# Softmax division moved behind the product with values, in two of the five attention stages of a four-layer transformer kernel

## The chip, the cores and the metric

The kernel runs on the 8 cores of one Trainium2 chip, one batch element to a core, with no traffic between cores. Its time is the device time of the slowest core, in microseconds (us). Three runs of the kernel before gave 518.0, 518.22 and 520.29 us; the median is 518.22 us.

## The reference

`x` is 112 tokens by 512 features for each batch element, and the context is 375 tokens by 512. Four layers follow each other: L0, L1 (two attentions, L1a and L1b, with 16 heads of 128), L2 and L3. L0, L2 and L3 have 16 heads of 32 features. Each layer ends with an MLP of 2048 hidden features. The part that the change touches is the attention of L2, and that of L3, in which queries come from `x` and keys and values from the context (L3 adds the 112 tokens of `x` to them, 487 in all):

```
scores = jnp.where(mask, scores, mask_value)
attn = jax.nn.softmax(scores, axis=-1)
out = jnp.einsum('bhqk,bhkd->bhqd', attn, v)
out = out.transpose(0, 2, 1, 3).reshape(B, LQ, D)
out = out @ cproj_w + cproj_b
```

A softmax is exp(score - max) divided by its sum over the keys. Everything is fp32, and products with large weights are made of three products of a high and a low part.

## The kernel before, in words

`make_plan` writes one ordered list of items. TensorE, ScalarE and VectorE each walk that same list and do their own share of each item in that order, so an engine that waits in one item holds all of its later items. Semaphores join the engines. Weights come by the SyncE queue into 12 slots; `place_units` gives out the slots by looking ahead in the list, counted in items.

A 16-head stage (group 9 is L2, group 10 is L3) works on four chunks c of four heads each. `wide_attention` runs over half chunks n = 0 to 7, two heads in each (c = n // 2), and puts for each n:

- `turn` n: TensorE transposes the probabilities of two heads (line 644, three tiles of keys a head in L2, four in L3) into the banks T_B and Q_B, and ScalarE copies them to `turned` (line 763).
- `warm`: products of the identity that TensorE does with no use of the result (line 576); `WARM` has their number for each place.
- `norm` n + 1: VectorE takes the reciprocal of two row sums (line 984) and scales the two rows of probabilities (line 988). TensorE's transposes wait for these rows.
- `scores` n + 3: TensorE makes six products (line 632) into two banks S_B, one a head; a bank is free when VectorE has added the mask and taken the lowest value (line 976, which also writes the row to `prob`).
- `exps` n + 2: ScalarE takes exp of two rows and adds up the row sum with it (line 822, with an accumulator read behind each).
- fillers: in L3 the two pieces of the split of the output weights (ScalarE line 763, VectorE line 903) at n = 0 and 2, and the keys of chunk 3 at n = 1.
- behind each odd n: `out` c - 1 (three products, lines 569 to 571, waiting for `attended` c - 1), `pv` c (line 665: the four heads' products with values, each into 32 partitions of PV_B, waiting for both copies of `turned`), and `attended` c: ScalarE adds the bias and writes the high part O (line 764), VectorE the low part (line 904).

After n = 7 comes `out` of chunk 3, in L2 with a product of the next stage's values (`values` 10, 1) ahead of it. Then `add` (line 1011), the norm and the MLP follow, each of which needs the one before.

Of the kernel before, what the change touches and what calls it, by code (L numbers as in the profile page):

```python
# [28 lines left out]
P = 128  # L29
# [5 lines left out]
WT = KC * GF  # L35
MU = 2048 // GF
SLOTS, KRING = 12, 5
HI, LO = 0, 1
H_ORDER = (0, 2, 1, 3)
BIG = float(np.finfo(np.float32).max)  # L40
# [40 lines left out]
for _n, _k in VECTORS:  # L81
# [2 lines left out]


WARM = {("start", 0): 34, ("norm", 7): 12, **{("norm", i): 4 for i in (0, 2, 3, 4)}, **{("h", i): 3 for i in range(8) if i not in (1, 3)},
        ("turn", 9, 0): 2, ("turn", 9, 1): 2, ("turn", 9, 2): 1, ("turn", 10, 0): 1, ("turn", 10, 1): 1, ("scores", 9): 3}


def pieces_of(unit):  # L90
# [4 lines left out]
def make_plan():  # L95
# [13 lines left out]
    def put(*items):  # L109
        plan.extend(items)  # L110
# [9 lines left out]
        return [("split " + kind, unit, piece) for piece in (0, 1)]  # L120

    def pair(kind, g, n):
        return [(kind, g, n // 2, n % 2)] if 0 <= n < 2 * GC else []

    def wide_attention(g, fillers, between=()):

        for n in range(2 * GC):
            c = n // 2
            put(*pair("turn", g, n))
            if ("turn", g, n) in WARM:  # L130
                put(("warm", "turn", g, n))
            put(*pair("norm", g, n + 1), *pair("scores", g, n + 3), *pair("exps", g, n + 2), *fillers[n])
            if n % 2 == 1:
                if c > 0:
                    put(("out", g, c - 1))
                put(("pv", g, c), ("attended", g, c))
        put(*between, ("out", g, GC - 1))

# [139 lines left out]
        LAST_READ[_u] = _item  # L278
LAST_READ[("ctx", 0)] = None
WEIGHTS = [u for u in UNITS if u[0] != "ctx"]  # L280

FIRST = {}
for _i, _item in enumerate(PLAN):
# [67 lines left out]

KV_USERS = [i for i in PLAN if i[0] in ("keys", "values")]
S_USERS = []
for _item in PLAN:
    if _item[0] == "scores":
# [19 lines left out]
def program(nc, ctx_d, xt_d, x_d, w_d, vec_d, rows_d, value_rows_d, mask_int_d, mask_bool_d, out_d):  # L377
    with ExitStack() as st:
# [3 lines left out]
        def sem(name):  # L382
# [28 lines left out]
        vec = sb("vec", [P, NV])  # L411
        ident = sb("ident", [P, P])
        vrow = sb("vrow", [8, GF])
        low, den, rden = sb("low", [P, 8]), sb("den", [P, 8]), sb("rden", [P, 8])
        stats, moments, rstd, zero, minus_half, warm = sb("stats", [P, 6]), sb("moments", [P, 2]), sb("rstd", [P, 2]), sb("zero", [P, 1]), sb("minus_half", [P, 1]), sb("warm", [P, 1])

# [14 lines left out]
        w_hi, k_hi, v_out, q_out, s_exp, t_out, o_hi, h_act, g_act, x_hi = (  # L431
            sem(n) for n in ("weights_hi", "keys_hi", "values_out", "query_out", "exps", "turned_out",
                             "attended_hi", "turned_h_low_half", "gelus", "x_hi"))
        w_split, k_split, q_hi, q_split, s_low, s_rden, s_prob, o_split, x_split = (
            sem(n) for n in ("weights_split", "keys_split", "query_hi", "query_split", "lowest", "reciprocals",
                             "probs", "attended_split", "x_split"))
# [36 lines left out]
            return v_out, N_VALUES.index(("values", g, t)) + 1  # L473

        def kv_free(item):
            return (k_split, NTH[item] + 1) if item[0] == "keys" else values_done(item[1], item[2])

        def s_free(item):
# [48 lines left out]
        @block.gpsimd  # L527
        def _(pool):
            pool.memset(raw_of(("ctx", 0))[:, 0:KC * LP].rearrange("p (k t) -> p k t", k=KC)[:, :, LC:LP], 0.0).then_inc(const, 1)
            pool.memset(zero[:], 0.0).then_inc(const, 1)  # L530
            pool.memset(ident[:], 0.0).then_inc(const, 1)
            pool.memset(minus_half[:], -0.5).then_inc(const, 1)
            pool.wait_ge(const, 4)
            pool.affine_select(out=ident[:], in_=ident[:], compare_op=ALU.not_equal, fill=1.0, base=0,
                               pattern=[[-1, P]], channel_multiplier=1).then_inc(const, 1)
            pool.dma_start(mask_i[0:LQ, 0:LC].bitcast(I32), mask_int_d.broadcast_to([LQ, LC])).then_inc(mask_i_in, 16)
            pool.wait_ge(*in_raw(("ctx", 0), 1))
            pool.dma_start(prob[0:LQ, 7, :].bitcast(U8)[:, 0:LC], mask_bool_d.broadcast_to([LQ, LC])).then_inc(mask_b_in, 16)
            pool.dma_start(value_rows[0:8, 0, :], value_rows_d[0]).then_inc(rows_in, 16)
            pool.dma_start(value_rows[0:8, 1, :], value_rows_d[1]).then_inc(rows_in, 16)  # L540
            pool.dma_start(x[0:LQ, :], x_d).then_inc(x_in, 16)
            for item in PLAN:
                if item[0] == "resid":
                    i = item[1]
                    if i == 0:
                        pool.wait_ge(x_in, 16)
                        pool.dma_start(brow[0:LQ, 0, :], rows_d[0:1, :].broadcast_to([LQ, D])).then_inc(brow_in[0], 16)
                    else:
                        pool.wait_ge(residual, i)
                    if i + 1 < len(ADDS):  # L550
                        pool.dma_start(brow[0:LQ, (i + 1) % 2, :], rows_d[i + 1:i + 2, :].broadcast_to([LQ, D])).then_inc(brow_in[(i + 1) % 2], 16)
                elif item[0] == "layernorm" and NORMS[item[1]][0] != "turn":
                    n = POWERED.index(item[1]) + 1
                    pool.wait_ge(variance, n)
                    pool.tensor_tensor(rstd[0:LQ, 0:1], rstd[0:LQ, 0:1], minus_half[0:LQ, :], ALU.pow).then_inc(powered, 1)
                elif item[0] == "norm" and item[2] == 0 and OF[item[1]].kind == "bias":

                    g = item[1]
                    pool.wait_ge(prepared, 2)
                    if g >= 2 and OF[g - 2].kind == "bias":  # L560
                        pool.wait_ge(pv_mm, NTH["attended", g - 2, GC - 1] + 1)
                    pool.dma_start(V[119:120, g % 2, 2, :], vrow[g - 1:g, :]).then_inc(vrow_in[g % 2], 16)
# [3 lines left out]
        def _(pe):  # L566
# [70 lines left out]
            def turn(item, g, c, part=None):  # L637

                L = OF[g]
                for n, j in enumerate(heads_of(item)):  # L640
                    bank_free(tq_free, (T_USERS, Q_USERS)[n], item, 1, n)
                    pe.wait_ge(s_prob, SCORE[g, c] + j + 1)
                    for t, (t0, m) in enumerate(L.tiles):
                        last = pe.transpose((T_B, Q_B)[n][0:m, t * LQ:(t + 1) * LQ], prob[0:LQ, score_row(g, SCORE[g, c] + j), t0:t0 + m], ident[0:LQ, 0:LQ])  # L644
                    last.then_inc(t_mm, 1)

            def pv(item, g, c):
                L = OF[g]
# [76 lines left out]

                pe.wait_ge((h_act, h_dve)[k // 2], 2 * i + k % 2 + 1)

            pe.wait_ge(const, 5)
            pe.wait_ge(mask_clear, 2)
            for item in PLAN:  # L730
                if item[0] == "keys":
# [6 lines left out]
                    scores(item, *item[1:])  # L738
                elif item[0] == "turn":
                    turn(item, *item[1:])  # L740
                elif item[0] == "pv":
                    pv(item, *item[1:])
                elif item[0] == "out":
# [12 lines left out]
        def _(act):  # L756
# [9 lines left out]
            def split(item, unit, piece):  # L766
                act.wait_ge(*in_raw(unit, piece))
                half = part_of(unit, piece)
                if unit[0] == "ctx":
                    act.wait_ge(const, 5)  # L770
                    ks = slice(2 * piece, 2 * piece + 2)
                    hi_of(ctx[:, HI, ks, 0:LP], raw_of(unit)[:, 0:KC * LP].rearrange("p (k t) -> p k t", k=KC)[:, ks, :]).then_inc(w_hi, 1)
                    return
# [40 lines left out]
            def exps(item, g, c, part=0):  # L814

                L = OF[g]
                for j in heads_of(item):
                    n = SCORE[g, c] + j
                    act.wait_ge(s_low, n + 1)
                    row = prob[0:LQ, score_row(g, n), 0:L.valid]  # L820
                    src = S_B[S_USERS.index(("scores", g, c, j)) % 2][0:LQ, 0:L.valid] if L.kind == "bias" else row
                    act.activation(row, src, ACT.Exp, bias=low[0:LQ, n % 8:n % 8 + 1], scale=-1.0,  # L822
                                   accum_out=den[0:LQ, n % 8:n % 8 + 1]).then_inc(s_exp, 1)

# [9 lines left out]
            def attended(item, g, c):  # L834

                L, a = OF[g], NTH[item] % 2
                at = COL[L.name + ".bv"] + 4 * L.groups.index(g) + c
                act.wait_ge(pv_mm, NTH[item] + 1)
                if NTH[item] > 1:
                    act.wait_ge(o_mm, NTH[item] - 1)  # L840
                hi_of(O[:, a, HI, :], PV_B[:, 0:LQ], bias=vec[:, at:at + 1]).then_inc(o_hi, 1)

            def turn_h(item, i):
                kind, scale, offset, _ = NORMS[i]
# [20 lines left out]
            act.dma_start(hT[:], xt_d).then_inc(xt_in, 16)  # L865
            act.dma_start(vec[:], vec_d).then_inc(vec_in, 16)
            first = True
            act.wait_ge(const, 5)
            load_table(ACT.Exp)
            for item in PLAN:  # L870
                if item[0] in ("split", "split hi"):
# [28 lines left out]
        def _(dve):  # L900
# [78 lines left out]
            def norm(item, g, c, part=0):  # L979
# [6 lines left out]
                for m in range(n, n + many):  # L986
                    row = prob[0:LQ, score_row(g, m), 0:L.valid]
                    dve.tensor_scalar(row, row, rden[0:LQ, m % 8:m % 8 + 1], None, ALU.mult).then_inc(s_prob, 1)  # L988

            def attended(item, g, c):  # L990
                L, a = OF[g], NTH[item] % 2
                at = COL[L.name + ".bv"] + 4 * L.groups.index(g) + c
                dve.wait_ge(o_hi, NTH[item] + 1)
                lo_of(O[:, a, LO, :], PV_B[:, 0:LQ], O[:, a, HI, :], bias=vec[:, at:at + 1]).then_inc(o_split, 1)

            def resid(item, i):

# [70 lines left out]
            for item in PLAN:  # L1068
# [17 lines left out]
                    scores(item, *item[1:])  # L1086
                elif item[0] == "norm":
                    norm(item, *item[1:])
                elif item[0] == "attended":
                    attended(item, *item[1:])  # L1090
                elif item[0] == "resid":
# [88 lines left out]
```

## Time and profile before

The profiled execution took 516.9 us, with a span of 514.9 us on its slowest core.

| what | value |
|---|---|
| median of 3 runs | 518.22 us |
| profiled execution, its own time | 516.9 us |
| span of the slowest core, and its granted TensorE clock | 514.9 us, 0.996 |
| TensorE busy | 497.1 us, 97% |
| VectorE busy | 309.0 us, 60% |
| ScalarE busy | 293.2 us, 57% |
| chain that ended last, TensorE's share | 75% |

The busy share is an average over stages. PE is TensorE's products, PEld its weight loads, DVE VectorE, ACT ScalarE, POOL GpSimd. In a timeline the duration of a product has a modelled end; when the next one starts tells better what it took.

### The profile page before, as it was taken

What the parts mean: (1) busy time and instruction counts of PE and PEld (TensorE: products, weight loads), DVE (VectorE), ACT (ScalarE), POOL (GpSimd) and SP (SyncE); (2) the same over time, 40 slices, a digit from 0 to 9 for tenths busy, and PEclk for the clock granted to TensorE, in tenths of its full rate; (3) what the DMA queues carried; (4) which work ended last, traced back from release to release, by engine and by line L of the source; (5) the groups of instructions that cost most, each with busy time, mean ns of one, the idle gap of its engine ahead of it and who ended that gap; (6) DMA issues with size and microseconds to landing.
All of it is one profiled execution on the core that took longest, in us unless ns stands there. A gap on an engine that the chain in (4) does not pass through costs nothing.

```text
span 514.9 us, 9173 instructions; the slowest of 8 cores (512.0 to 514.9 us)
## 1 busy us (share of the span) xinstructions
PE 497.1 (97%) x3404; PEld 430.9 (84%) x3404; DVE 309.0 (60%) x684; ACT 293.2 (57%) x640; POOL 17.2 (3%) x38
## 2 busy tenths in 40 slices
PE   7899999999989999999999999999999998999897
PEld 7767789889979899989989999888887797876785
DVE  2486834854765646855565656637577365388372
ACT  3357745744655656745564646636749465279371
POOL 2100000010000000010000000000000100000000
PEclk9899999999999999999999999999999999999999
DMA  7996238789400816472090734858991089930000
GB/s 201 314 344 201 83 109 262 191 245 321 138 0 3 250 75 191 152 234 99 13 303 12 205 123 147 263 181 204 321 323 71 18 217 294 293 116 2 2 1 18
DMA packets 24394, 84.21 MB, mean 164 GB/s; under 512 B 3040, under 2 KB 3824, under 8 KB 24352
## 3 DMA queue, kind: packets, MB, share of 16 engines
q1 hardware_dynamic: 22848, 80.70, 50.8%
q0 software_dynamic: 1216, 2.55, 1.9%
q8 instruction: 29, 0.48, 0.4%
q10 hardware_dynamic: 288, 0.37, 0.3%
q14 instruction: 13, 0.11, 0.1%
HBM read 83.37 MB, written 0.23 MB: 162 GB/s over the span
## 4 chain that ended last, share of the span: by engine, by line
PE 75%; issue 15%; DVE 5%; ACT 3%; DMA 2%; POOL 0%; SPq 0%; POOLq 0%; ACTq 0%
PE bank L569 15%; PE bank L571 14%; PE bank L570 14%; PE bank L698 8%; PE bank L616 7%; PE bank L632 5%; PE bank L644 4%; PE bank L657 4%; DVE wsp L903 2%; DMA raw<-ctx_t 2%; PE bank L576 1%; ACT wsp L763 1%; PE bank L665 1%; ACT prob L822 1%; PE bank L686 1%
## 5 line engine op out<-in xcount | busy, mean ns | idle before, releaser
L903 DVE TENSOR_TENSOR wsp<-raw,wsp 128x1024 fp32r<-128x1024 f32 (+1 forms) x100 | 117.6, 1201 | 31.7 <-ACT wsp L763 31.5
L763 ACT ACTIVATE wsp<-raw 128x1024 fp32r<-128x1024 f32 (+1 forms) x100 | 100.7, 1041 | 8.4 <-PE bank L571 8.4
L569 PE MATMUL bank<-ctx,wsp 128*128 128x376 f32 (+1 forms) x176 | 64.6, 367 | 2.9 <-DVE wsp L903 2.9
L571 PE MATMUL bank<-ctx,wsp 128*128 128x376 f32 (+1 forms) x176 | 60.8, 346 | 0.0
L570 PE MATMUL bank<-ctx,wsp 128*128 128x376 f32 (+1 forms) x176 | 60.8, 345 | 0.0
L698 PEld LDWEIGHTS bank<-hT,raw 128*128 128x128 f32 x512 | 58.8, 192 | 0.9
L698 PE MATMUL bank<-hT,raw 128*128 128x112 f32 x512 | 58.9, 275 | 0.0
L569 PE MATMUL bank<-wsp,ctx 128*128 128x512 f32 (+3 forms) x140 | 57.4, 410 | 0.8 <-DVE wsp L903 0.8
L571 PE MATMUL bank<-wsp,ctx 128*128 128x512 f32 (+3 forms) x140 | 55.2, 395 | 0.0
L570 PE MATMUL bank<-wsp,ctx 128*128 128x512 f32 (+3 forms) x140 | 55.0, 393 | 0.0
L763 ACT ACTIVATE V<-bank 128x512 f32<-128x512 f32 (+3 forms) x35 | 20.9, 597 | 47.1 <-PE bank L571 47.0
L632 PE MATMUL bank<-K,Q 32*112 32x488 f32 (+2 forms) x240 | 45.5, 374 | 0.9 <-issue 0.8
L616 PE MATMUL bank<-hT,raw 128*128 128x112 f32 x352 | 41.0, 275 | 0.0
L616 PEld LDWEIGHTS bank<-hT,raw 128*128 128x128 f32 x352 | 40.3, 192 | 0.2
L569 PEld LDWEIGHTS bank<-ctx,wsp 128*128 128x128 f32 x176 | 33.5, 190 | 6.2 <-DVE ctx L903 3.0
L644 PE MATMUL bank<-ident,prob 112*128 112x112 f32 (+3 forms) x272 | 36.4, 263 | 1.9 <-DVE prob L988 1.2
L904 DVE SCALAR_TENSOR_TENSOR K<-bank,vec,K 128x375 fp32r<-128x375 f32 (+2 forms) x44 | 27.5, 624 | 15.2 <-ACT K L764 15.2
L822 ACT ACTIVATE prob<-prob,low 112x488 f32<-112x488 f32 (+1 forms) x48 | 31.8, 671 | 7.6 <-DVE low L976 7.6
L644 PEld LDWEIGHTS bank<-ident,prob 112*128 112x128 f32 (+3 forms) x272 | 29.4, 142 | 8.0 <-issue 4.2
L632 PEld LDWEIGHTS bank<-K,Q 32*112 32x112 f32 (+1 forms) x240 | 27.4, 172 | 9.1 <-issue 3.0
L571 PEld LDWEIGHTS bank<-ctx,wsp 128*128 128x128 f32 x176 | 33.5, 191 | 1.2
L570 PEld LDWEIGHTS bank<-ctx,wsp 128*128 128x128 f32 x176 | 33.6, 191 | 1.0
(96 smaller groups left out, 762.5 us busy)
## 6 DMA issues: line engine op xcount, KB each, us to landing
raw<-weights SPq DMA_DIRECT2D x150, 512.0 KB, 8.2
brow<-bias_rows POOLq DMA_DIRECT2D x9, 224.0 KB, 7.3
raw<-weights SPq DMA_DIRECT2D x4, 256.0 KB, 10.1
raw<-ctx_t SPq DMA_DIRECT2D x2, 375.0 KB, 8.0
hT<-x_t ACTq DMA_DIRECT2D x1, 224.0 KB, 5.9
x<-x_rows POOLq DMA_DIRECT2D x1, 224.0 KB, 8.4
out<-x SPq DMA_DIRECT2D x1, 224.0 KB, 2.3
mask_i<-mask_int POOLq DMA_DIRECT2D x1, 164.1 KB, 9.6
```

The source lines that it names most:

```text
L569: pe.matmul(out, lhs(HI), rhs(HI), start=start, stop=False)
L570: pe.matmul(out, lhs(HI), rhs(LO), start=False, stop=False)
L571: return pe.matmul(out, lhs(LO), rhs(HI), start=False, stop=stop)
L616: last = pe.matmul(half_bank((T_B, Q_B), c), w[:, k, c * P:(c + 1) * P], hT[:, k, :], start=k == H_ORDER[0], stop=k == H_ORDER[-1])
L632: last = pe.matmul(S_B[S_USERS.index(user) % 2][0:LQ, 0:L.cols], Q[r, a, c * LQ:(c + 1) * LQ], K[r, slot, b, 0:L.cols], start=(a, b) == (H ...
L644: last = pe.transpose((T_B, Q_B)[n][0:m, t * LQ:(t + 1) * LQ], prob[0:LQ, score_row(g, SCORE[g, c] + j), t0:t0 + m], ident[0:LQ, 0:LQ])
L657: last = pe.matmul(PV_B[:, 0:LQ], V[0:m, g % 2, t, c * P:(c + 1) * P], PT[0:m, CHUNK[g, c] % 2, t * LQ:(t + 1) * LQ], start=t == 0, stop=t ...
L698: last = pe.matmul(b[:, c * LQ:(c + 1) * LQ], w[:, k, c * P:(c + 1) * P], hT[:, k, :], start=k == H_ORDER[0], stop=k == H_ORDER[-1])
L763: return act.activation(dst, src, ACT.Copy, scale=scale)
L822: act.activation(row, src, ACT.Exp, bias=low[0:LQ, n % 8:n % 8 + 1], scale=-1.0, accum_out=den[0:LQ, n % 8:n % 8 + 1]).then_inc(s_exp, 1)
L903: return dve.tensor_tensor(dst, src, hi.bitcast(F32), ALU.subtract)
L904: return dve.scalar_tensor_tensor(dst, src, bias, hi.bitcast(F32), ALU.add, ALU.subtract)
```

## The change

In L2 and L3 (`DIVIDED_LATER`) the `norm` items are gone, and exp no longer adds up a row sum. The transposes wait for exp. A new item `sums` stands ahead of each `pv`: products of a 128 x 32 tile of ones with the transposed probabilities give, for each head, its row sums on the head's 32 partitions, in one of the two banks of keys and values. VectorE inverts them, multiplies the product with values by them into `attn`, and ScalarE and VectorE make the high and low part from `attn`. Three products of the warm-ups are left out.

```
+DIVIDED_LATER = (9, 10)
-        ("turn", 9, 0): 2, ("turn", 9, 1): 2, ("turn", 9, 2): 1, ("turn", 10, 0): 1, ("turn", 10, 1): 1, ("scores", 9): 3}
+        ("turn", 9, 0): 2, ("turn", 9, 1): 1, ("turn", 10, 0): 1, ("scores", 9): 3}
...
     def pair(kind, g, n):
+        if kind == "norm" and g in DIVIDED_LATER:
+            return []
...
                     put(("out", g, c - 1))
+                if g in DIVIDED_LATER:
+                    put(("sums", g, c))
                 put(("pv", g, c), ("attended", g, c))
...
-KV_USERS = [i for i in PLAN if i[0] in ("keys", "values")]
+KV_USERS = [i for i in PLAN if i[0] in ("keys", "values", "sums")]
...
 (TensorE)
-                    pe.wait_ge(s_prob, SCORE[g, c] + j + 1)
+                    pe.wait_ge(s_exp if g in DIVIDED_LATER else s_prob, SCORE[g, c] + j + 1)
...
+            def sums(item, g, c):
+                L = OF[g]
+                bank_free(kv_free, KV_USERS, item, 2)
+                b = KV_B[KV_USERS.index(item) % 2]
+                pe.wait_ge(*turn_done(("turn", g, c, 1)))
+                for t, (_, m) in enumerate(L.tiles):
+                    for j in range(L.nh):
+                        last = pe.matmul(b[j * L.dh:(j + 1) * L.dh, 0:LQ], ones[0:m, :], turned[0:m, j, t * LQ:(t + 1) * LQ],
+                                         start=t == 0, stop=t == len(L.tiles) - 1)
+                last.then_inc(sum_mm, 1)
...
 (ScalarE)
+                    if g in DIVIDED_LATER:
+                        act.activation(row, src, ACT.Exp, bias=low[0:LQ, n % 8:n % 8 + 1], scale=-1.0).then_inc(s_exp, 1)
+                        continue
...
-                act.wait_ge(pv_mm, NTH[item] + 1)
+                if g in DIVIDED_LATER:
+                    act.wait_ge(divided, DIVISIONS.index(item) + 1)
+                else:
+                    act.wait_ge(pv_mm, NTH[item] + 1)
...
-                hi_of(O[:, a, HI, :], PV_B[:, 0:LQ], bias=vec[:, at:at + 1]).then_inc(o_hi, 1)
+                hi_of(O[:, a, HI, :], attn[:] if g in DIVIDED_LATER else PV_B[:, 0:LQ], bias=vec[:, at:at + 1]).then_inc(o_hi, 1)
...
 (VectorE)
+            def sums(item, g, c):
+                dve.wait_ge(sum_mm, NTH[item] + 1)
+                dve.reciprocal(rsum[:], KV_B[KV_USERS.index(item) % 2][:, 0:LQ]).then_inc(inverted, 1)
...
+                if g in DIVIDED_LATER:
+                    dve.wait_ge(pv_mm, NTH[item] + 1)
+                    dve.wait_ge(inverted, NTH["sums", g, c] + 1)
+                    dve.tensor_tensor(attn[:], PV_B[:, 0:LQ], rsum[:], ALU.mult).then_inc(divided, 1)
                 dve.wait_ge(o_hi, NTH[item] + 1)
-                lo_of(O[:, a, LO, :], PV_B[:, 0:LQ], O[:, a, HI, :], bias=vec[:, at:at + 1]).then_inc(o_split, 1)
+                lo_of(O[:, a, LO, :], attn[:] if g in DIVIDED_LATER else PV_B[:, 0:LQ], O[:, a, HI, :], bias=vec[:, at:at + 1]).then_inc(o_split, 1)
```

GpSimd fills the tile of ones at the start, which raises the count of constants that the other engines wait for from 5 to 6.

## Rows read from the trace of the kernel before

**Rows 1.** The page: busy time, and the chain that ended last by engine.

```profile
PE 497.1 (97%) x3404; PEld 430.9 (84%) x3404; DVE 309.0 (60%) x684; ACT 293.2 (57%) x640; POOL 17.2 (3%) x38
PE 75%; issue 15%; DVE 5%; ACT 3%; DMA 2%; POOL 0%; SPq 0%; POOLq 0%; ACTq 0%
```

**Rows 2.** Windows of L2, L3: us; busy PE, PEld, DVE, ACT, POOL; clock, DMA share, GB/s.

```profile
384.75:402.21 17.46, 16.34 (x194) 12.00 (x193) 12.60 (x48) 14.10 (x45) 0.00 (x0) 1.00 0.22 84
456.13:478.42 22.29, 21.43 (x216) 15.23 (x216) 17.69 (x51) 19.71 (x48) 0.00 (x0) 1.00 0.15 49
```

**Rows 3.** Chain of waits through L2 and just behind: start, us, what.

```profile
395.76 1.17 ACT prob L822 x4
399.50 0.43 DVE prob L988
400.06 0.81 PE bank L644 x6
```

**Rows 4.** Timeline, L2: start, us, engine, line, out<-in, count, [idle before <-releaser].

```profile
388.54 0.54 PEld L665 LDWEIGHTS bank<-turned,V 128*32 128x32 f32 x24 [0.26 <-issue]
389.26 0.64 PEld L644 LDWEIGHTS bank<-ident,prob 112*128 112x128 f32 x6 [0.17 <-issue]
389.40 0.35 ACT L764 ACTIVATE O<-bank,vec 128x112 fp32r<-128x112 f32 x1 [0.23 <-PE bank L665]
389.81 0.79 ACT L763 ACTIVATE turned<-bank 128x336 f32<-128x336 f32 x2
389.81 0.30 PEld L576 LDWEIGHTS bank<-ident 128*128 128x128 f32 x2
390.24 0.44 PEld L632 LDWEIGHTS bank<-K,Q 32*112 32x112 f32 x6
392.11 0.44 PEld L632 LDWEIGHTS bank<-K,Q 32*112 32x112 f32 x5 [0.24 <-DVE low L976]
393.69 0.54 PEld L665 LDWEIGHTS bank<-turned,V 128*32 128x32 f32 x24 [0.38 <-issue]
```

**Rows 5.** Timeline, L3: a DVE stretch, then the last chunk's end.

```profile
469.27 0.16 DVE L984 RECIPROCAL rden<-den 112x2 f32<-112x2 f32 x1
470.24 0.66 DVE L976 CUSTOM_DVE_ANT_0 prob<-bank,mask_i 112x488 f32<-112x488 f32 x1
476.76 0.96 PE L644 MATMUL bank<-ident,prob 112*128 112x112 f32 x8 [0.70 <-ACT turned L763]
478.42 0.77 PEld L665 LDWEIGHTS bank<-turned,V 128*32 128x32 f32 x32 [0.45 <-issue]
479.49 0.35 ACT L764 ACTIVATE O<-bank,vec 128x112 fp32r<-128x112 f32 x1 [1.14 <-PE bank L665]
480.33 0.17 PEld L569 LDWEIGHTS bank<-wsp,O 128*112 128x112 f32 x1 [1.14 <-issue]
```

**Rows 6.** Groups by shape, DVE, whole span: line, operation, shapes, count, busy, mean ns.

```profile
L904 DVE SCALAR_TENSOR_TENSOR O<-bank,vec,O 128x112 fp32r<-128x112 f32 x44 | 14.5, 330 | 21.1 <-ACT O L764 20.9
L903 DVE TENSOR_TENSOR Q<-prob,Q 128x112 fp32r<-128x112 f32 x44 | 12.1, 275 | 1.5
L988 DVE TENSOR_SCALAR prob<-prob,rden 112x375 f32<-112x375 f32 x16 | 5.9, 411 | 0.3
L984 DVE RECIPROCAL rden<-den 112x1 f32<-112x1 f32 x32 | 5.2, 163 | 22.8 <-ACT prob L822 22.8
L984 DVE RECIPROCAL rden<-den 112x2 f32<-112x2 f32 x24 | 3.8, 156 | 0.0
L1026 DVE TENSOR_SCALAR rstd<-moments 112x1 f32<-112x1 f32 x5 | 0.8, 154 | 0.2
```

**Rows 7.** Timeline, ACT: one exp of L2, its accumulator read, the next exp.

```profile
385.98 0.61 ACT L822 ACTIVATE prob<-prob,low 112x375 f32<-112x375 f32 x1
386.48 0.20 ACT L822 ACTIVATION_READ_ACCUMULATOR prob<-prob,low 112x1 f32 x1
386.57 0.60 ACT L822 ACTIVATE prob<-prob,low 112x375 f32<-112x375 f32 x1
```

More of the change, by code:

```diff
@@ L280 @@
 WEIGHTS = [u for u in UNITS if u[0] != "ctx"]
+DIVISIONS = [i for i in PLAN if i[0] == "attended" and i[1] in DIVIDED_LATER]
 FIRST = {}
@@ L413, in program @@
         vrow = sb("vrow", [8, GF])
+        ones, attn, rsum = sb("ones", [P, 32]), sb("attn", [P, LQ]), sb("rsum", [P, LQ])
         low, den, rden = sb("low", [P, 8]), sb("den", [P, 8]), sb("rden", [P, 8])
@@ L433, in program @@
                              "attended_hi", "turned_h_low_half", "gelus", "x_hi"))
+        sum_mm, inverted, divided = sem("sums_mm"), sem("sums_inverted"), sem("attended_divided")
         w_split, k_split, q_hi, q_split, s_low, s_rden, s_prob, o_split, x_split = (
@@ L475, in kv_free @@
         def kv_free(item):
+            if item[0] == "sums":
+                return inverted, NTH[item] + 1
             return (k_split, NTH[item] + 1) if item[0] == "keys" else values_done(item[1], item[2])
@@ L532, in _ @@
             pool.memset(minus_half[:], -0.5).then_inc(const, 1)
-            pool.wait_ge(const, 4)
+            pool.memset(ones[:], 1.0).then_inc(const, 1)
+            pool.wait_ge(const, 5)
             pool.affine_select(out=ident[:], in_=ident[:], compare_op=ALU.not_equal, fill=1.0, base=0,
@@ L726, in h_ready @@
                 pe.wait_ge((h_act, h_dve)[k // 2], 2 * i + k % 2 + 1)
-            pe.wait_ge(const, 5)
+            pe.wait_ge(const, 6)
             pe.wait_ge(mask_clear, 2)
@@ L740, in _ @@
                     turn(item, *item[1:])
+                elif item[0] == "sums":
+                    sums(item, *item[1:])
                 elif item[0] == "pv":
@@ L769, in split @@
                 if unit[0] == "ctx":
-                    act.wait_ge(const, 5)
+                    act.wait_ge(const, 6)
                     ks = slice(2 * piece, 2 * piece + 2)
@@ L867, in _ @@
             first = True
-            act.wait_ge(const, 5)
+            act.wait_ge(const, 6)
             load_table(ACT.Exp)
@@ L1088, in _ @@
                     norm(item, *item[1:])
+                elif item[0] == "sums":
+                    sums(item, *item[1:])
                 elif item[0] == "attended":
```

## The prediction

> **What bounds the kernel now.** I read the page first. TensorE is busy 97% of the span, and it holds 75% of the chain that ended last, with another 15% of issue time [rows 1]. Then the two stretches that change, by windows: in L2's attention (384.75 to 402.21) TensorE is busy 16.34 of 17.46 us and in L3's (456.13 to 478.42) 21.43 of 22.29, at clock 1.00, while VectorE has 12.60 and 17.69, ScalarE 14.10 and 19.71 [rows 2]. So TensorE has 1.1 and 0.9 us of idle time in them, the others far more. The chain of waits through L2 shows where TensorE is not the bound: in the third chunk it runs over exp on ScalarE (1.17 us for a pair, behind the copies of `turned`), and ahead of the last turn over the scaling, 0.43 us on VectorE, from where the transposes start at 400.06 [rows 3]. L3's last turn waits the same way, 0.70 us [rows 5]. Elsewhere in the chunks the chain stays on TensorE, whose scores products wait at most for a bank that VectorE reads (0.24 us at 392.11) [rows 4]: a ring of scores and lowest values that the change leaves as it is.
>
> I then followed the timeline of each chunk, kept every order of the list, and put in the new durations. The parts below are what came out.
>
> **Products of ones (added).** They have the shapes of `pv`: the same 32 columns, the same 112 queries, three or four tiles for four heads. `pv` takes 24 instructions in 0.54 us in L2 [rows 4] and 32 in 0.77 us in L3 [rows 5]. Four chunks of each: 4 x 0.54 + 4 x 0.77 = 5.2 us. They stand between `out` and `pv` in TensorE's order, wait for the same copies of `turned` as `pv`, and so can't fill the time in which TensorE waits for these. All of it is on the path: the next turn, scores and everything behind start later. Of the two issue gaps around `pv` (0.38 ahead at 393.69, 0.17 behind at 389.26) [rows 4] I add none, since both products have one tile shape. The Trainium skill (TensorEngine Tiling (Array Packing), Key Properties) says that changing the tiling mode drains the engine, while a change of tile does not; by that too `sums` next to `pv` is free of a gap, and a gap of 0.38 for each would come to 3.0 us more.
>
> **Warm-ups (removed).** Two instructions take 0.30 us of issue [rows 4] and another two some 0.23. The one behind turn 2 of L2 stands on the path: scores follow at 390.24 where transposes alone would let them start at 390.00, so -0.24. The other two stand where scores wait for a bank anyway, and give -0.1 together. Sum -0.35. Ends for the three: 0 and -0.7.
>
> **Scalings (removed).** VectorE loses, for each pair, a reciprocal of 0.16 and two scalings of 0.41 [rows 6], some 0.93 us with gaps, 16 times. Most of it lies beside TensorE. It shows in three places. The last turn of each stage waited for it (0.83 us in L2, from the chain's 399.50 to 400.06, and 0.70 in L3 [rows 3, 5]), but it then waits for the bank that the copy of turn 6 must leave. That copy is now late itself (next part), so of 1.5 us only 0.4 is won. In L3, VectorE comes to the lowest values of chunk 3 at 470.24 only, 0.97 us after it began on the row ahead of them at 469.27 [rows 5]; with a split and the later sums in the same place this gives 0.6 back. At L3's start the first lowest values come earlier, -0.15. Sum -1.15.
>
> **Exp without sums.** The accumulator read starts 0.50 after its exp and the next exp 0.09 after that (385.98, 386.48, 386.57) [rows 7]. So each of 32 exps gives 0.09 on ScalarE, 0.37 a chunk. It is used up by the next part.
>
> **The longer way behind `pv` (added).** Before, ScalarE wrote O 0.85 us after `pv` began (388.54 to 389.40), and the copies of the next turn followed at 389.81 [rows 4], just when their transposes were ready. Now VectorE multiplies first. I take 0.28 for 128 x 112 (0.275 for two SBUF operands, 0.33 for the three-operand form from PSUM [rows 6]) and 0.05 for the semaphore. The reciprocal of the sums starts some 0.5 ahead of `pv`'s end. A reciprocal of 1 element takes 163 ns, of 2 elements 156, and a TENSOR_SCALAR of one element 154 [rows 6]. From 1 to 2 elements it gets no longer, so I take one element a beat as elsewhere on VectorE, 0.28 us, hidden beside `pv`. The upper bound takes the 9 ns by which the one-element form exceeds TENSOR_SCALAR as a price for each element: 112 x 9 + 150 = 1.16 us. What is queued: on ScalarE the copies of the next turn stand behind O, and come 0.33 later than their transposes allow; on VectorE the next lowest values stand behind O's low part, but their scores need longer than that. ScalarE's lateness delays the last bank of `turned` in the third chunk of both stages, and there `sums` waits for it 0.2 (L2) and 0.5 us (L3): +0.7. At the end, L2 has a product with values (12 matmuls of 512 columns) ahead of the last `out`, which hides the 0.33. L3 has none: from `pv` to `out` it is 1.91 us now (478.42 to 480.33) [rows 5], and 0.33 more, +0.35.
>
> The Trainium skill (VectorE: DVE Perf Modes, the hardware budget) has the reciprocal as an iterated divide "on slices 0-1 with a repeat count of 8". Read as eight beats an element this would be some 0.95 us for 112, an estimate; read as a chain through the pipe, one beat. The trace's 163 and 156 ns for 1 and 2 elements speak for the second reading.
>
> **Sum.** 5.2 - 0.35 - 1.15 + 0.7 + 0.35 = +4.75 us, about 1.7 of it in L2 and 3.0 in L3. Between the stages each MLP needs what is ahead of it, so nothing absorbs L2's part. The profiled execution's 516.9 us (span 514.9 and 2.0 around it) becomes 521.6. It lies 1.3 us under the median of the runs; on the median, 518.2 + 4.7 = 522.9 us.
>
> **Rivals.**
>
> (A) Slow reciprocal. If it takes near 1.1 us, the multiply no longer finds it ready: it comes 0.4 to 0.75 later in each chunk, VectorE's next lowest values with it, and the copies of the next turn. By the same walk +1.1 in L2 and +1.3 in L3, and at the tail 0.2 of that. Time 518.2 + 7.2 = 525.4. For it: the page's sentence and the 9 ns. Against it: 2 elements cost no more than 1.
>
> (B) ScalarE and VectorE are the real pace. The lighter side then carries: the two last-turn waits give 1.5, exp without sums 32 x 0.09 = 2.9, warm-ups 0.7, while `sums` falls into time in which TensorE is waiting. Only the tail's 0.35 is added: -4.7, so 513.5 us, faster. It decides if TensorE's products are in truth shorter than they are drawn, so that its 1.1 and 0.9 us of idle time [rows 2] are too small. For it: ScalarE's pair of exps in the chain [rows 3]. Against it: the windows, and that `sums` waits for the last copy.
>
> (C) Half of that. The relief covers most of the products of ones, as DVE's order is freed in every chunk and not in one: 4.7 less some 3.5, so 519.4, no change that could be told (a measurement of this kernel tells 0.5%, 2.6 us).
>
> (D) Slots. The list has eight items fewer in these stages, and `place_units` looks ahead in items; a weight may be asked for later and TensorE wait for it. In the stretches here DMA is at 0.22 and 0.15 of its time [rows 2], so there is room; a late 512 KB piece would cost a few us: 526.
>
> **How the numbers follow.** My forecast 0.58, (A) 0.14, (B) 0.08, (C) 0.15, (D) 0.05. The forecast's own range is 520.9 to 524.7: ends of the warm-ups, half of the gains at the last turns, a gap of 0.1 a chunk. The range for 8 in 10 takes in most of (A) and of (C): 519.3 to 526.0. Faster by over 0.5% (under 515.6): 0.08. Within: (C) and the low edge of the forecast, 0.19. Slower (over 520.8): 0.73.
>
> **What would show it.** In the trace after, `sums` should take 0.54 us of weight loads in L2 and 0.77 in L3, `pv` start right behind; the stretch from turn 0 to the end of the last `pv` should grow by about 1.7 us in L2 and 2.7 in L3. The reciprocal of 128 x 112 should be near 0.28 and the multiply's start be set by `pv`, not by it; exps should follow each other 0.50 apart in L2. L3's `pv` to `out` should be 2.25. I am wrong if the first turns of chunks 1 to 3 start less than 0.3 us later each than before, relative to the turn two earlier, or if the reciprocal is over 0.6 us.

## The result

The changed kernel takes 525.46 us (median of 4 runs, 524.91 to 527.81) beside 518.12 us of the kernel before (4 runs, 518.0 to 520.29) in the same session: a ratio of 1.0141, with a 95% interval of 1.0112 to 1.0170. It is slower by 7.3 us. The profiled execution took 524.91 us. In some executions of any of these kernels the cores of one die were granted a lower clock and took some per cent longer; times and ratios in this document are of the others.

The page of the kernel after, its busy times and its chain by engine:

```profile
PE 501.8 (96%) x3622; PEld 435.8 (83%) x3622; DVE 304.7 (58%) x652; ACT 290.8 (56%) x608; POOL 17.3 (3%) x39
PE 73%; issue 15%; DVE 5%; ACT 3%; DMA 2%; POOL 0%; SPq 0%; DVEq 0%; POOLq 0%; ACTq 0%
```

TensorE has 4.7 us more of work than in [rows 1]; VectorE has 4.3 us less, ScalarE 2.4 less. What the lighter engines gave back did not make up for it.

**Where the time went.** Each stage ends with an `add` on VectorE, and from one add to the next a stage takes the same time on every core, to 0.1 us (save for three kernels, on cores of their own, where it took longer: one core each of e1_copy and e4_broadcast, and e9_sums_ahead_of_out; the last two come up again below). So the timeline of these adds tells where a difference is. Here are the medians over the 8 cores of each profile, in us (each number is the time between two starts of `add`; the last column is both stages less those of before):

```
kernel                 to 1st add  MLP0   L1a     L1b    MLP1   L2     MLP2   L3     MLP3   L2+L3
before                 77.17       30.30  113.09  115.84 32.71  35.38  30.68  44.64  30.16   0
after                  78.31       30.30  113.08  115.83 32.71  37.87  30.67  48.70  30.16  +6.55
e1_copy                77.05       30.29  113.09  115.85 32.71  37.10  30.69  47.34  30.16  +4.42
e2_copy_one_tile       77.03       30.29  113.10  115.85 32.70  35.54  30.68  46.01  30.16  +1.53
e3_no_division         78.50       30.30  113.09  115.85 32.71  34.40  30.68  43.67  30.16  -1.95
e4_broadcast           77.62       30.29  113.10  115.84 32.71  35.48  30.69  46.12  30.16  +1.58
e5_warm_back           77.83       30.28  113.09  115.85 32.71  38.12  30.68  48.71  30.16  +6.81
e7_multiply_only       77.85       30.29  113.10  115.85 32.71  34.72  30.68  44.77  30.16  -0.53
e8_norm_early          77.77       30.28  113.08  115.83 32.70  34.88  30.67  44.21  30.16  -0.93
e9_sums_ahead_of_out   77.81       30.29  113.10  115.85 32.71  39.71  30.68  52.37  30.16 +12.06
e10_out_warm           78.70       30.30  113.11  115.85 32.70  40.48  30.68  50.83  30.16 +11.29
```

L2 takes 2.49 us more, L3 4.06 more, and nothing else in between changes by over 0.03. Only the way to the first add differs freely, from 75.7 to 81.4 us over cores and kernels, the stretch in which the first weights arrive; the slowest core had 78.8 before and 80.0 after, which is the rest of the 7.8 us by which the two profiled spans differ. Of the kernels that start as the changed one does, e1_copy and e2_copy_one_tile have 77.05 and 77.03 here, no more than the kernel before, so the change to the start does not show in it.

The groups of the kernel after for the new lines (line, engine, operation, names, shapes, count, busy us, mean ns):

```profile
L1023 DVE RECIPROCAL rsum<-bank 128x112 f32<-128x112 f32 x8 | 6.8, 855 | 10.3 <-PE bank L666 10.3
L1031 DVE TENSOR_TENSOR attn<-bank,rsum 128x112 f32<-128x112 f32 x8 | 2.2, 275 | 0.8
```

The reciprocal of 128 x 112 takes 855 ns, three times what was forecast. The multiply takes 275 ns, as it was taken from [rows 6]. The timeline of the kernel after in L2's second chunk (start, us, engine, line, as in [rows 4]):

```profile
395.28 0.54 PEld L666 LDWEIGHTS bank<-turned,ones 128*32 128x32 f32 x24 [0.38 <-issue]
395.79 0.61 PEld L688 LDWEIGHTS bank<-turned,V 128*32 128x32 f32 x24
396.14 0.86 DVE L1023 RECIPROCAL rsum<-bank 128x112 f32<-128x112 f32 x1 [0.76 <-PE bank L666]
396.58 0.64 PEld L655 LDWEIGHTS bank<-ident,prob 112*128 112x128 f32 x6 [0.17 <-issue]
397.10 0.28 DVE L1031 TENSOR_TENSOR attn<-bank,rsum 128x112 f32<-128x112 f32 x1
397.41 0.39 ACT L789 ACTIVATE O<-attn,vec 128x112 fp32r<-128x112 f32 x1 [1.72 <-DVE attn L1031]
397.70 0.77 ACT L788 ACTIVATE turned<-bank 128x336 f32<-128x336 f32 x2
397.83 0.34 DVE L935 SCALAR_TENSOR_TENSOR O<-attn,vec,O 128x112 fp32r<-128x112 f32 x1 [0.46 <-ACT O L789]
398.12 0.55 DVE L1007 CUSTOM_DVE_ANT_0 prob<-bank,mask_b 112x375 f32<-112x375 f32 x1
398.19 0.68 PEld L655 LDWEIGHTS bank<-ident,prob 112*128 112x128 f32 x6 [0.43 <-ACT turned L788]
```

The products of ones take 0.54 us, `pv` follows with no gap, and the next turn starts at 396.58. But the multiply stands behind the reciprocal's end (397.00), not behind `pv`. So ScalarE idles 1.72 us until 397.41, the copies of the turn begin 1.1 us after its transposes began, where it was 0.55 in [rows 4], and the turn after it waits for a bank (0.43 us at 398.19). L3's end in the kernel after:

```profile
485.66 0.83 PEld L688 LDWEIGHTS bank<-turned,V 128*32 128x32 f32 x32
486.02 0.86 DVE L1023 RECIPROCAL rsum<-bank 128x112 f32<-128x112 f32 x1 [2.92 <-PE bank L666]
486.98 0.28 DVE L1031 TENSOR_TENSOR attn<-bank,rsum 128x112 f32<-128x112 f32 x1
487.29 0.39 ACT L789 ACTIVATE O<-attn,vec 128x112 fp32r<-128x112 f32 x1 [2.45 <-DVE attn L1031]
488.16 0.17 PEld L580 LDWEIGHTS bank<-wsp,O 128*112 128x112 f32 x1 [1.67 <-issue]
```

From `pv` to `out` it is 2.50 us, beside 1.91 in [rows 5].

### The profile page after: what moved, and what is told of

Same layout as the page of the kernel before. It is cut to its first block, busy times and chain, and to the rows that moved or that the text cites. A ratio compares the mean times of both kernels' runs of the same rounds, so it can differ in the third digit from the quotient of the medians.

```text
span 522.7 us, 9562 instructions; the slowest of 8 cores (519.9 to 522.7 us)
## 1 busy us (share of the span) xinstructions
PE 501.8 (96%) x3622; PEld 435.8 (83%) x3622; DVE 304.7 (58%) x652; ACT 290.8 (56%) x608; POOL 17.3 (3%) x39
## 4 chain that ended last, share of the span: by engine, by line
PE 73%; issue 15%; DVE 5%; ACT 3%; DMA 2%; POOL 0%; SPq 0%; DVEq 0%; POOLq 0%; ACTq 0%
PE bank L580 15%; PE bank L582 14%; PE bank L581 14%; PE bank L721 8%; PE bank L627 7%; PE bank L643 5%; PE bank L680 4%; PE bank L655 3%; DMA raw<-weights 2%; DVE wsp L934 2%; ACT wsp L788 1%; PE bank L587 1%; PE bank L688 1%; PE bank L709 1%; DVE rsum L1023 0%
## 5 line engine op out<-in xcount | busy, mean ns | idle before, releaser
L893 ACT ACTIVATE prob<-bank,vec 128x112 f32<-128x112 f32 x64 | 17.5, 361 | 29.3 <-PE bank L721 29.3
```

Of the source, the lines that this page charges most:

```text
L893: last = act.activation(gelu[:, u % 2, c * LQ:(c + 1) * LQ], b[:, c * LQ:(c + 1) * LQ], function, bias=vec[:, at:at + 1])
```

## The experiments

The numbers of the table are from one execution of each kernel. The theory (P): the products of ones are wholly on TensorE's path, the longer way behind `pv` adds some, and the slow reciprocal some more; the relief of VectorE and ScalarE gives little. The rivals: (Q) the slow reciprocal is the main cost; (B) the relief is large, and something else eats it.

**A copy for the reciprocal (e1_copy).**

```
-dve.reciprocal(rsum[:], KV_B[...][:, 0:LQ]).then_inc(inverted, 1)
+dve.tensor_copy(rsum[:], KV_B[...][:, 0:LQ]).then_inc(inverted, 1)
```

> The changed kernel with a copy in place of the reciprocal of the row sums (the division by the sums is so left undone). In the changed kernel the reciprocal of 128 x 112 takes 0.855 us and the multiply starts 0.1 us behind its end. Theory P (the products of ones are all on TensorE's path, and the slow reciprocal adds a smaller part on top): a copy takes some 0.27 us and hides beside the product with values; by the walk through the chunks this takes 0.8 us from L2 and 1.1 from L3, so 525.5 - 1.9 = 523.6 us. Rival Q (the slow reciprocal is the main cost, the products of ones mostly fill time in which TensorE waits): -5 us or more, at or under 520.5.

Measured: 522.66 us, ratio to before 1.0087 (1.0061 to 1.0114). By the stages L2 falls by 0.77 and L3 by 1.36, 2.13 in all. The timeline of e1_copy in the second chunk of L2, on core 3:

```profile
392.23 0.61 PEld L688 LDWEIGHTS bank<-turned,V 128*32 128x32 f32 x24
392.57 0.28 DVE L1023 COPY rsum<-bank 128x112 f32<-128x112 f32 x1 [0.76 <-PE bank L666]
393.15 0.28 DVE L1031 TENSOR_TENSOR attn<-bank,rsum 128x112 f32<-128x112 f32 x1 [0.31 <-PE bank L688]
393.46 0.39 ACT L789 ACTIVATE O<-attn,vec 128x112 fp32r<-128x112 f32 x1 [1.77 <-DVE attn L1031]
```

VectorE now has 0.31 us to spare ahead of the multiply, which waits for `pv`, as the prediction drew it. The sum is near theory P's 1.9 and far from Q's 5. With a fast instruction here the change would still have cost 4.4 us.

**One tile of ones (e2_copy_one_tile).** On top of e1_copy:

```
-for t, (_, m) in enumerate(L.tiles):
+for t, (_, m) in enumerate(L.tiles[:1]):
```

> The copy of e1_copy, and products of ones over the first tile of keys alone (8 instructions instead of 24 in L2 and 32 in L3; the row sums are so incomplete). Theory P: each instruction left out takes its 0.0225 us of TensorE off the path: 4 x 0.36 + 4 x 0.58 = 3.7 us less than e1_copy, about 519.9 us. Rival Q: at most 1 us less than e1_copy.

Measured: 519.67 us, ratio 1.0038 (1.0018 to 1.0058). Beside e1_copy, L2 falls by 1.56 (1.44 expected), L3 by 1.33 (2.3 expected). L2's instructions have their full price. In L3 some 1.0 us is missing: a part of the products there cost nothing, so theory P's "each instruction left out" holds for L2 alone. That they lay beside another wait is likely and was not followed. Still, 2.9 us is not Q's 1.

**Nothing of the division (e3_no_division).** The items `sums`, the reciprocal and the multiply are gone; O is read from PV_B as before.

> The changed kernel with no products of ones, no reciprocal and no multiply (nothing divides the probabilities in L2 and L3): what the removal of the scalings, of exp's row sums and of three warm-ups gives by itself. Theory P: warm-ups 0.35, last turns 1.0, VectorE's order in L3 0.6, L3's start 0.15, exp on ScalarE 0.4: 518.1 - 2.5 = 515.6 us. Rival B (ScalarE and VectorE are the real pace of these stages): -5 us or more, 513 us or under.

Measured: 516.39 us, ratio 0.9970 (0.9947 to 0.9993). The stages give -0.98 in L2 and -0.97 in L3. This is all that undivided probabilities, exp without sums and three warm-up products left out bring here: 1.95 us, under the 2.5 that theory P gave. Rival B, with 5 or more, falls.

**The multiply alone (e7_multiply_only).** On e3_no_division:

```
+dve.memset(rsum[:], 1.0)
...
+dve.tensor_tensor(attn[:], PV_B[:, 0:LQ], rsum[:], ALU.mult).then_inc(divided, 1)
```

> e3_no_division with the multiply put back on VectorE, by a tile of ones set once at the start: no products of ones and no reciprocal. It measures the longer way from the product with values to the attended rows by itself. Theory P: by the walk this link delays the copies of the next turn by 0.3 in each chunk, which TensorE feels in the third chunk and at the last turn (0.3 to 0.6 a stage), and L3's tail by 0.33: L2 +0.3 to +0.6, L3 +0.7 to +1.0 us over e3_no_division. Rival: only the tail shows, L2 0, L3 +0.35.

Measured over e3_no_division: L2 +0.32, L3 +1.10, at the low end of theory P's range in L2 and just over its high end in L3. One multiply of 0.275 us in the chain, four times a stage, takes back 1.42 of the 1.95 us. In L3 it costs more than its tail, so the rival falls.

**Warm-ups back (e5_warm_back).**

```
-("turn", 9, 0): 2, ("turn", 9, 1): 1, ("turn", 10, 0): 1,
+("turn", 9, 0): 2, ("turn", 9, 1): 2, ("turn", 9, 2): 1, ("turn", 10, 0): 1, ("turn", 10, 1): 1,
```

> The changed kernel with the three warm-up products put back (2, 2 and 1 behind the turns 0, 1 and 2 of L2, 1 and 1 in L3). Read from the stages of the profile, which outside L2 and L3 agree to 0.03 us from kernel to kernel. Theory P: +0.25 to +0.35 us in L2, 0 to +0.1 in L3. Rival: they filled time in which TensorE waited, so no change at all.

Measured over the kernel after: L2 +0.25, L3 +0.01, so the one in L3 was off the path. The size in L2 is that of one product on the path; the run puts both back at once.

**What a reciprocal costs (e6_sizes).**

```
+for width in (1, 2, 4, 8, 16, 32, 64, 112):
+    for src in (attn, KV_B[0]):
+        dve.wait_ge(probe, n)
+        dve.reciprocal(rsum[:, 0:width], src[:, 0:width]).then_inc(probe, 1)
```

> The changed kernel with a row of reciprocals behind its work, on 128 partitions with 1, 2, 4, 8, 16, 32, 64 and 112 elements, each once from SBUF and once from a bank, and of 112 elements on 32 and 112 partitions. The changed kernel's 0.855 us for 112 elements, beside 0.156 for 2, makes 6.4 ns an element if it is even. Theory 1 (each element has a price): a straight line, 0.16 + 0.0064 x elements, the same from SBUF and from a bank, and no effect of the partitions. Theory 2 (a fixed step above a few elements, or the bank is slow): 8 to 64 elements near 0.8, or SBUF under 0.4 us for 112.

The groups of e6_sizes by shape:

```profile
L1150 DVE RECIPROCAL rsum<-bank 128x112 f32<-128x112 f32 x1 | 0.9, 857 | 0.0
L1150 DVE RECIPROCAL rsum<-attn 128x112 f32<-128x112 f32 x1 | 0.9, 853 | 0.0
L1154 DVE RECIPROCAL rsum<-attn 32x112 f32<-32x112 f32 x1 | 0.8, 841 | 0.0
L1150 DVE RECIPROCAL rsum<-attn 128x64 f32<-128x64 f32 x1 | 0.6, 553 | 0.0
L1150 DVE RECIPROCAL rsum<-attn 128x16 f32<-128x16 f32 x1 | 0.3, 253 | 0.0
L1150 DVE RECIPROCAL rsum<-attn 128x8 f32<-128x8 f32 x1 | 0.2, 203 | 0.0
L1150 DVE RECIPROCAL rsum<-attn 128x2 f32<-128x2 f32 x1 | 0.2, 166 | 0.0
L1150 DVE RECIPROCAL rsum<-attn 128x1 f32<-128x1 f32 x1 | 0.2, 164 | 0.0
```

From 8 to 16 elements +50 ns, from 64 to 112 +300: 6.25 ns an element in both places. 153 + 6.25 x elements gives 203, 253, 553 and 853. Theory 1 holds: the bank adds 4 ns, and 32 partitions take as long as 128 but for 12 ns. With 2 elements the line still fits (165.5 for 166); with 1 it gives 159 for 164, so between 1 and 2 elements there are 2 ns, less than the slope.

**The division by a spread reciprocal (e4_broadcast).** ScalarE keeps the row sums; an item `invert` inverts 112 x 4 of them; `sums` becomes

```
+for j in range(L.nh):
+    last = pe.matmul(b[j * L.dh:(j + 1) * L.dh, 0:LQ], rden[0:LQ, n + j:n + j + 1].broadcast_to([LQ, 32]), ident[0:LQ, 0:LQ], start=True, stop=True)
```

> Another way to the same division: ScalarE adds up the row sums in exp as before, VectorE inverts 112 x 4 of them (0.16 us), and TensorE spreads the four reciprocals over 32 partitions each with four products of the identity (8 instructions, some 0.18 us) ahead of the product with values; VectorE copies them from the bank (0.27 us, beside the product with values) and multiplies. Nothing is left out. Theory P: like e2_copy_one_tile, and 0.3 for exp's accumulator reads: 520.2 us. Rival Q: the same as e1_copy less 0.5, near 520.

Measured: 520.05 us, ratio 1.0035 (1.0016 to 1.0054); L2 +0.10, L3 +1.48 over before. A quarter to a third of the products, and no long reciprocal, give back 5.0 of the 6.55 us. Theory P and rival Q forecast nearly the same time here, so this run does not decide between them; it lies at e2_copy_one_tile's +1.53, which has as few products and a copy in the reciprocal's place. It computes the whole and is still not better than the kernel before: beside e3_no_division, the multiplies, the copies, the small products and exp's row sums cost 3.5 us, where the scalings that they replace, with the same row sums, cost 1.7.

**Products of ones ahead of `out` (e9_sums_ahead_of_out).**

```
+if g in DIVIDED_LATER:
+    put(("sums", g, c))
 if c > 0:
     put(("out", g, c - 1))
```

> The changed kernel with the products of ones ahead of the output product of the chunk before, so that the slow reciprocal lies beside that product. Theory P: it gives back the part of the slow reciprocal in chunks 1 to 3 (some 0.3 us a chunk and stage, 1.8 in all), and pays where TensorE must wait for the last copy of the turn ahead of the output product and for two changes of tile shape (0.2 each, 1.2 to 2.4): -0.5 to +0.8 us on L2 and L3 together. Rival: changes of tile shape cost nothing, -1.8 us.

Measured: L2 +1.84, L3 +3.67 over the kernel after; both theories miss. In the kernel after, `out` fills time until the last copy of the turn is there; now the products of ones wait for that copy with nothing ahead, and `out` and the rest wait behind them. On core 3 of e9_sums_ahead_of_out, where the clock held, second chunk and then third:

```profile
393.86 0.57 PEld L666 LDWEIGHTS bank<-turned,ones 128*32 128x32 f32 x24 [0.65 <-issue]
394.61 0.17 PEld L580 LDWEIGHTS bank<-wsp,O 128*112 128x112 f32 x1 [0.17 <-issue]
395.48 0.54 PEld L688 LDWEIGHTS bank<-turned,V 128*32 128x32 f32 x24 [0.38 <-issue]
397.64 0.81 PE L655 MATMUL bank<-ident,prob 112*128 112x112 f32 x6
399.53 0.79 PE L666 MATMUL bank<-turned,ones 128*32 128x112 f32 x24 [1.07 <-ACT turned L788]
```

The second chunk also shows issue gaps of 0.65, 0.17 and 0.38 us ahead of `sums`, `out` and `pv`, where the kernel after has some 0.25, 0.38 and none ahead of `out`, `sums` and `pv`: `sums` no longer stands next to `pv`, whose shape it shares. By these rows the gaps are some 0.2 us of the loss in a chunk and the wait the rest, an estimate; no run takes them apart.

On some cores the clock fell as well, in L2 on two of the eight and in L3 on six. Windows of core 4 of the same kernel (us; busy PE, PEld, DVE, ACT, POOL; granted clock, DMA share, GB/s):

```profile
387.34:392.35 5.01, 4.55 (x73) 3.48 (x73) 3.76 (x12) 3.31 (x9) 0.00 (x0) 1.00 0.63 243
392.35:393.74 1.39, 1.36 (x25) 1.05 (x25) 0.57 (x4) 0.88 (x2) 0.00 (x0) 0.54 0.09 32
393.74:395.29 1.55, 1.55 (x7) 0.75 (x4) 0.86 (x1) 0.00 (x0) 0.00 (x0) 0.50 0.06 13
395.29:396.25 0.96, 0.96 (x25) 0.79 (x24) 0.00 (x0) 0.00 (x0) 0.00 (x0) 0.70 0.00 0
```

**The same with warm-ups in that wait (e10_out_warm).**

```
+if c > 0:
+    warm_up(b, 4)
 pe.wait_ge(*turn_done(("turn", g, c, 1)))
```

> e9_sums_ahead_of_out with four warm-up products (0.46 us) ahead of each wait for the last copy of the turn in chunks 1 to 3. In e9_sums_ahead_of_out some cores show a granted clock of 0.5 for some 3 us in L2 or L3, behind a wait of TensorE at this place; on the cores without it L2 took 39.7 us or less and L3 51.5 to 52.4, so most of its loss over the changed kernel (37.9 and 48.7) is in the order itself. Theory K (order): the clock stays at 1.00 on all cores and L2 and L3 stay near the values of the undisturbed cores. Rival (clock): with the clock held, L2 and L3 fall to those of the changed kernel or under them.

Measured: L2 40.5 and L3 50.8 on all eight cores, with the granted clock at 1.00 in both stages. On e9's undisturbed cores it was 39.7 (six cores) and 50.9 (two cores); the 51.5 to 52.4 in the expectation read too much of L3 as undisturbed. So the clock cost e9 some 1.5 us of L3 in the median and none of L2, and the order of the list the rest, beside 37.9 and 48.7 in the kernel after. Theory K holds.

**The scaling earlier on VectorE (e8_norm_early).** The kernel before, with one item moved:

```
 n = 5: put(("pv", g, c), ("norm", g, 3, 1), ("attended", g, c))
 n = 6: no norm
```

> The kernel before, with one item moved on VectorE alone: the scaling of the last half chunk stands ahead of the low part of the attended rows of chunk 2, in all three 16-head stages. In the kernel before the last turn of L2 waits 0.8 us for this scaling and that of L3 0.7, and the scaling itself waits behind the attended rows. Theory P: the turn then waits for its bank alone, -0.5 us in each of L2 and L3, and as much in L0: 518.2 - 1.5 = 516.7 us. Rival: the low part comes later by the scaling's 0.9 us and the output product waits for it, no gain or +0.3.

The last turn of L2, its one line of the kernel before and then e8_norm_early:

```profile
400.06 0.81 PE L644 MATMUL bank<-ident,prob 112*128 112x112 f32 x6 [0.83 <-DVE prob L988]
```

```profile
399.24 0.17 DVE L984 RECIPROCAL rden<-den 112x2 f32<-112x2 f32 x1 [0.91 <-ACT prob L822]
399.97 0.66 PEld L644 LDWEIGHTS bank<-ident,prob 112*128 112x128 f32 x6 [0.49 <-ACT turned L763]
400.00 0.81 PE L644 MATMUL bank<-ident,prob 112*128 112x112 f32 x6 [0.34 <-DVE prob L988]
400.09 0.33 DVE L904 SCALAR_TENSOR_TENSOR O<-bank,vec,O 128x112 fp32r<-128x112 f32 x1
```

The wait ahead of the transposes falls from 0.83 to 0.34 us. The stages fall by 0.50 in L2 and 0.43 in L3, as forecast; L0's part, forecast as much again, lies on the way to the first add, which scatters too much to show it. The timed ratio is 0.9989 (0.9967 to 1.0011), too small for timing to tell. The table shows the gain and the times do not. No kernel of this study is faster than the one before by its times with the whole computed.

## Why the prediction was right in its direction and missed in its size

The forecast was 522.9 us, with a range of 519.3 to 526.0; 525.46 lies in it, near the upper end. Slower was given 0.73. Its likeliest case was not what happened: rival (A), given 0.14 and priced at 525.4, was, by its mechanism. That it meets 525.46 so closely is in part luck: over both stages (A) came to +7.15 and 6.55 was measured, and 0.8 us lie outside them. Each row of the table is a difference of two kernels, and the rows add up because of the way they are taken: another order of leaving things out could price them differently. Point by point, forecast and measured in us over both stages:

| step | forecast | measured | from |
|---|---|---|---|
| products of ones | +5.2 | +4.95 | e1_copy less e7_multiply_only (with VectorE's copy) |
| warm-ups | -0.35 | -0.26 | e5_warm_back |
| scalings and exp's sums gone | -1.15 | -1.69 | e3_no_division, less the warm-ups |
| longer way behind `pv` | +1.05 | +1.42 | e7_multiply_only less e3_no_division |
| slow reciprocal | 0 (rival +2.4) | +2.13 | after less e1_copy |
| sum | +4.75 | +6.55 | |

- **The step that failed** is the price of the reciprocal: "I take one element a beat as elsewhere on VectorE, 0.28 us, hidden beside `pv`". It takes 0.855. I drew that from 163 ns for one element and 156 for two [rows 6]. These are two places in the kernel: the first stands behind a wait of the engine (its row carries 22.8 us of idle time), the second behind none. e6_sizes, where all wait alike, has 164 and 166. In e8_norm_early one 112 x 2 reciprocal has a wait ahead of it and takes 166 ns, its fellows without one 156. So the place is worth some 10 ns, more than the 6 of an element, and it turned the sign of what I read. Yet even the 2 ns of equal places would have given only some 0.4 us for 112. The upper bound, 9 ns an element, was nearer than the value taken, and 1 to 2 elements can't carry an extrapolation to 112. By the prediction's own sign, a reciprocal of over 0.6 us, its likeliest case was wrong.
- The Trainium skill's sentence (VectorE: DVE Perf Modes, the hardware budget: an iterated divide "on slices 0-1 with a repeat count of 8") bore on this. Its first reading gave an estimate of 0.95 us, without a fixed part; with the 0.153 that e6_sizes shows it would be some 1.1. The runs show 6.25 ns an element and 0.853 to 0.857 us. A TENSOR_TENSOR of 128 x 1024 takes 1222 ns in the kernel before and one of 128 x 112 275, or 1.04 ns an element, so the reciprocal is nearer to six such beats than to eight; the sentence pointed the right way and the row was misread.
- **What followed from it was drawn rightly.** Rival (A) said +1.1 in L2 and +1.3 in L3; it is 0.77 and 1.36, by the way named (multiply late, then the copies, then the next turn).
- **The likeliest case without that step** said 1.7 in L2 and 3.0 in L3; e1_copy, which has a copy of 0.27 us there, shows 1.72 and 2.70. Part of this is luck, as its terms miss both ways and cancel: the relief was 0.54 more than forecast and the longer way cost 0.37 more. "All of it is on the path" held for L2's products of ones (2.38 for 2.16) and not for L3's (2.57 for 3.08), as e2_copy_one_tile also has it.
- One reading was set down wrongly: the 0.83 us "from the chain's 399.50 to 400.06" are not in that chain, whose two starts lie 0.56 apart. It is TensorE's idle time ahead of the transposes, in the row shown at e8_norm_early, so the sum stands.
- **Rivals (B) and (C)**: the relief is real (1.7 us) but some two fifths of (B)'s 4.4; the products do not fall into TensorE's waits, but for some 0.5 us in L3. (C) needed 3.5 us of cover, which is not there. (D): the slots and the order of the loads are the same in both kernels, and the stages outside L2 and L3 do not move.
- The tail of L3 was to be 2.25 from `pv` to `out`; it is 2.50, and 2.32 in e1_copy, so 0.2 of it is the reciprocal, as (A) had it.
- Some 0.8 us of the 7.3 lie outside both stages. The time to the first add differs by more than that between cores and executions of any of these kernels, and e1_copy and e2_copy_one_tile, with the same start, do not have it. The time around the span is 2.2 us in the changed kernel's four runs and was 2.0 before; what makes these 0.2 was not followed.

## What to carry to other kernels

Before work is moved from a side engine to the bound one, price the relief alone: leave the operation out and see what the chain gives. Here that was 1.95 us, and the cheapest replacement tried costs 3.5. An instruction weighs by its place: eight multiplies in the chain, 2.2 us of VectorE in all, cost 1.4 us, while 32 scalings, some 14 us of VectorE mostly beside TensorE, gave back 1.7 with exp's row sums. And a reciprocal of a broadcast row is the wrong size: invert the few sums (112 x 4) first and spread them after. That brought 5.0 us here, of which the reciprocal's length is 2.1 and most of the rest is the smaller number of products.

## What the runs showed of the hardware

- VectorE's reciprocal costs 153 ns + 6.25 ns an element of the free dimension for 2 to 112 elements, within 4 ns from SBUF or from a bank, and within 12 ns for 32 as for 128 partitions (e6_sizes). A copy of the same 128 x 112 takes 273 ns.
- In e9_sums_ahead_of_out TensorE waited for 0.36 to 1.07 us for a copy once a chunk. On some cores it was then granted 0.50 of its clock (1.2 GHz instead of 2.4), for 3 to 4 us on core 4 and some 7 on core 7 in L2, and ran at 1.00 on others of the same execution with the same waits. L2 took 41.3 and 43.5 us there instead of 39.7; on core 7 a pause of 1.7 us within the products of ones is part of that, and its cause is open (core 5 of e1_copy has one of 0.64 us in the same products with the clock at 1.00). Core 2 of e4_broadcast shows the same fall in L3, at 0.50 from 469 to 472 us, behind a pause of 1.52 us. With four warm-up products in the wait (e10_out_warm) the clock stayed at 1.00 on all eight cores, and L2 took 0.8 us more. Each is one execution, and they ran on different chips, so how sure the cure is stays open.
- A stage's time from add to add repeats to some 0.1 us over cores, and outside L2 and L3 over kernels and executions too, where whole times of one kernel scatter by 1 to 3 us. For a change of under 0.3% it is the better instrument.
